# A decoder layer on one core: self attention with the values as the stationary operand and another order of its batch, cross attention with its second projection a batch ahead and its inputs turned sooner

## The chip, the cores and the metric

The kernel runs on one core of a Trainium2 chip, as one program. Its time is the device time of the launch in microseconds (us). Five engines work beside each other and wait for one another by semaphores: TensorE (PE; its weight loads are the row PEld), VectorE (DVE), ScalarE (ACT), GpSimd (POOL) and SyncE (SP), which here only issues transfers. The median of three runs before the change is 3563.93 us (3561.48 to 3564.22). The profiled execution took 3558.03 us, and its span from first to last instruction is 3556.3 us.

## The reference

Sixteen sequences of 256 rows and 512 columns pass through one decoder layer in float32:

```python
def _L0_attn_ref(x, ...):            # 16 heads of 32
    xn = (x - mu) * rsqrt(var + LN_EPS) * ln_gamma + ln_beta
    q, k, v = heads(xn @ Wq + bq), heads(xn @ Wk + bk), heads(xn @ Wv + bv)
    q, k = apply_rope(q), apply_rope(k)
    probs = softmax(causal(q @ k.T / sqrt(32)))
    return x + (probs @ v) @ Wo + bo
def _L0_xattn_ref(query, key, value, ...):   # 16 heads of 64, |i - j| <= 128
    return (softmax(windowed(q @ k.T / 8)) @ v) @ Wo
x = layernorm(x + self_attention(x))
x = layernorm(x + cross_attention(x, ctx, ctx))
x = layernorm(x + experts(x))        # 2 of 8 experts per sequence
```

(Shortened; `causal` and `windowed` stand for the masks.)

## The kernel before, in words

Three stages follow one another, each over 16 batches: self attention, cross attention, experts. Every product is made of float32 operands split in a high part (fp32r) and a low part, the rest: `product3` (lines 45 to 50) is three matmuls, high by high, high by low and low by high. So whatever comes out of PSUM and is used again costs an ACT copy (the high part) and a DVE subtraction (the low part), and only the DVE step gives the PSUM bank back. The order of the steps is written out by hand for each engine (lists of steps; a prefix `n` is work for the next batch, `p` for the one before), and each engine runs its list strictly in order.

**Self attention** (lines 190 to 707). The lists `PE1`, `DVE1`, `ACT1`, `POOL1` (lines 96 to 107) give one batch. It has four groups `g` of four heads. Per group: `S` (line 663) makes the scores of four heads with 24 small matmuls into four banks; DVE adds the mask and takes the row maximum (line 532, two instructions per head); ACT takes the exponential in place (line 454, two per head); `T` (line 671) turns 12 blocks of 128x128, four to a bank, ACT and DVE split them into `pTh` and `pTl` (lines 459, 538); `O` multiplies by the values. In `values` (lines 608 to 634) the turned probabilities are the stationary operand and the values of one head the moving one, only 66 and 34 columns wide (high, low, and a column of ones whose product is the sum of the row): 24 matmuls to a group, two of them after each matmul of a dense step. A dense step (`nproj`, `nval`, `val`, `py`; lines 599 to 606, 686) is 12 matmuls of 512 columns: two projections of queries and two of keys, two of values, two of the output per batch. DVE takes the reciprocal of the sum and adds the halves (lines 518, 519), POOL divides (line 407), and `pot` (line 699) turns the result back, eight blocks to a batch, for the output projection `py` of the batch before. Other steps: `nz` (679) turns the normalised input, `nnorm` (508, DVE) normalises it after `nstat` (499, 502; POOL takes the root, 382 to 384), `nproj` goes through DVE (bias, 564) and POOL (rotation, 395 to 402) and is turned by `nturn` (693), four steps of four blocks. Four banks form the ring; a step waits until the step four places ahead of it has been freed by DVE (`Ring`, lines 164 to 184).

**Cross attention** (lines 835 to 1237). Eight pairs `m` of heads: `S(m)` (1171), `prj(m+1)` (24 matmuls of 256 columns, the queries and keys of the next pair), `V(m-1)` (1187, 1188; here the values already are stationary), a filler (`v`: part of the values; `xt`: turns the finished rows; `y(m-3)`: output projection, six matmuls of 512 columns, line 1208), then `T(m)` (1179), which waits for DVE (1081), ACT (1027) and POOL (980) to bring out the probabilities. `pair_pe`, `pair_act`, `pair_dve` (lines 718 to 757) write that order. `nx` turns the inputs of the next batch. At the end stand `nprj 0`, `V 7`, `nv 0`, `y 6`, `nS 0`, `nv 2`, `y 7`; DVE's last step is `end` (1123 to 1136: adds the residual, takes the statistics), POOL takes the root in the next batch (`deviation`, 988), DVE normalises in pair 1 (`norm`, 1119), and SP stores and loads `acc` again (926 to 945).

## Time and profile before

| what | us |
|---|---|
| median of 3 runs | 3563.93 |
| profiled execution | 3558.03 |
| its span | 3556.3 |
| PE busy | 3401.6 (96%) |
| weight loads busy | 3012.0 (85%) |
| DVE busy | 1824.4 (51%) |
| ACT busy | 1601.9 (45%) |
| POOL busy | 1239.1 (35%) |

The busy time of PE is not its peak: a matmul's duration holds its latency, and neighbours overlap. What a matmul costs is read from the distance of two starts in the timeline. In the timeline, a row merges neighbours of one kind and gives their count behind an x.

### The profile page before, as it was taken

The numbers are of one execution on the slowest core, as the hardware profiler recorded it, in microseconds if no ns is written. First come the engines' busy times: TensorE is split into PE (matmuls) and PEld (weight loads), VectorE is DVE, ScalarE is ACT, GpSimd is POOL, SyncE is SP. The second block draws the span as 40 slices with busy tenths as digits, with TensorE's granted clock in tenths as the row PEclk, the third lists the DMA queues.
The fourth block names the chain that finished last, engine by engine and source line by source line (L and its number), as shares of the span: only waits on it lengthen the run. The fifth ranks groups of instructions, "written<-read, shape, count | busy, mean of one in ns | idle before, by whom it ended". The sixth has DMA issues, their size and how long they took to land. (4 is left out here: it accounts for less than half of the span.)

```text
span 3556.3 us, 71258 instructions
## 1 busy us (share of the span) xinstructions
PE 3401.6 (96%) x23735; PEld 3012.0 (85%) x23735; DVE 1824.4 (51%) x4570; ACT 1601.9 (45%) x3722; POOL 1239.1 (35%) x1743
## 2 busy tenths in 40 slices
PE   6999999998999999999999969999999999999997
PEld 5888888886888888888888759899998988988987
DVE  5777777775766566666666532422224343334331
ACT  2444444444666556665666532322224343334331
POOL 3555555552444444444444401121112122122111
PEclk8999999997999999999999979999999999999999
DMA  2000010003110100110001031411114431313321
GB/s 85 25 35 29 24 35 35 35 30 136 37 42 29 41 31 34 41 41 29 35 35 36 19 138 53 147 53 53 49 51 147 147 140 60 127 71 142 106 90 43
DMA packets 97810, 225.86 MB, mean 64 GB/s; under 512 B 7776, under 2 KB 8032, under 8 KB 97760
## 3 DMA queue, kind: packets, MB, share of 16 engines
q1 hardware_dynamic: 83936, 174.89, 13.8%
q0 software_dynamic: 13824, 50.34, 3.9%
q8 instruction: 27, 0.44, 0.1%
q14 instruction: 23, 0.19, 0.0%
HBM read 165.40 MB, written 59.80 MB: 63 GB/s over the span
## 5 line engine op out<-in xcount | busy, mean ns | idle before, releaser
L1567 ACT ACTIVATE e_hf<-e_H,e_b1cur 128x256 f32<-128x256 f32 x512 | 215.4, 473 | 901.4 <-PE e_H L50 900.9
L48 PE MATMUL e_H<-e_xh,e_w1h 128*128 128x256 f32 x2048 | 581.0, 284 | 26.1 <-DVE e_w1l L1624 13.1
L1630 DVE TENSOR_TENSOR e_hl<-e_hf,e_hh 128x512 fp32r<-128x512 f32 x256 | 165.6, 689 | 833.5 <-ACT e_hh L1573 833.5
L49 PE MATMUL e_H<-e_xl,e_w1h 128*128 128x256 f32 x2048 | 580.8, 284 | 0.0
L50 PE MATMUL e_H<-e_xh,e_w1l 128*128 128x256 f32 x2048 | 580.8, 284 | 0.0
L48 PEld LDWEIGHTS e_H<-e_xh,e_w1h 128*128 128x128 f32 x2048 | 394.0, 192 | 34.0 <-issue 16.0
L48 PE MATMUL e_Y<-e_w2h,e_hh 128*128 128x512 f32 x1024 | 400.2, 391 | 4.0 <-DVE e_hl L1630 3.5
L49 PE MATMUL e_Y<-e_w2l,e_hh 128*128 128x512 f32 x1024 | 399.9, 391 | 0.0
L50 PE MATMUL e_Y<-e_w2h,e_hl 128*128 128x512 f32 x1024 | 398.3, 389 | 0.0
L49 PEld LDWEIGHTS e_H<-e_xl,e_w1h 128*128 128x128 f32 x2048 | 394.0, 192 | 4.6
L50 PEld LDWEIGHTS e_H<-e_xh,e_w1l 128*128 128x128 f32 x2048 | 394.0, 192 | 0.0
L1027 ACT ACTIVATE c_probs<-c_probs,c_negmax 128x256 f32<-128x256 f32 x512 | 255.7, 500 | 167.2 <-DVE c_negmax L1081 167.2
L48 PE MATMUL c_R<-c_inTh,c_wh 128*128 128x256 f32 x1024 | 302.0, 295 | 3.6 <-DVE c_inTl L1104 2.0
L50 PE MATMUL c_R<-c_inTh,c_wl 128*128 128x256 f32 x1024 | 290.5, 284 | 0.0
L49 PE MATMUL c_R<-c_inTl,c_wh 128*128 128x256 f32 x1024 | 290.4, 284 | 0.0
L977 POOL TENSOR_TENSOR c_rsum<-c_sums,c_minus 128x2 f32<-128x2 f32 x256 | 179.1, 700 | 257.7 <-ACT c_probs L1027 257.7
L454 ACT ACTIVATE a_probs<-a_probs,a_negmax 128x128 f32<-128x128 f32 (+1 forms) x512 | 185.2, 445 | 175.3 <-DVE a_negmax L532 175.3
L980 POOL TENSOR_SCALAR c_probs<-c_probs,c_rsum 128x256 f32<-128x256 f32 x512 | 241.0, 483 | 52.7 <-POOL c_rsum L977 52.7
L1528 POOL DMA_DIRECT2D x<-e_acc x32 | 23.7, 742 | 643.1 <-DVE e_mv L1675 643.1
L48 PEld LDWEIGHTS e_Y<-e_w2h,e_hh 128*128 128x128 f32 x1024 | 192.7, 188 | 41.2 <-DVE e_hl L1630 3.7
L50 PEld LDWEIGHTS e_Y<-e_w2h,e_hl 128*128 128x128 f32 x1024 | 192.3, 188 | 40.8
L49 PEld LDWEIGHTS e_Y<-e_w2l,e_hh 128*128 128x128 f32 x1024 | 192.7, 188 | 35.2
(208 smaller groups left out, 8558.1 us busy)
## 6 DMA issues: line engine op xcount, KB each, us to landing
e_raw<-in_L_ffn_W_dram SPq DMA_DIRECT2D x64, 1024.0 KB, 7.3
e_xraw<-x2T SPq DMA_DIRECT2D x32, 512.0 KB, 3.2
e_acc<-x POOLq DMA_DIRECT2D x32, 512.0 KB, 4.2
x<-e_acc POOLq DMA_DIRECT2D x32, 512.0 KB, 3.1
out_dram<-e_res POOLq DMA_DIRECT2D x32, 512.0 KB, 3.2
a_xs<-in_x_dram SPq DMA_DIRECT2D x17, 512.0 KB, 3.2
x<-c_acc SPq DMA_DIRECT2D x17, 512.0 KB, 2.8
x2T<-c_outT SPq DMA_DIRECT2D x17, 512.0 KB, 2.9
```

The lines of the kernel that those rows point to most:

```text
L48: pe.matmul(out, sh, mh, start=first, stop=False)
L49: pe.matmul(out, sh, ml, start=False, stop=False)
L50: return pe.matmul(out, sl, mh, start=False, stop=last)
L454: last = act.activation(probs[:, j, S_COL[t]], probs[:, j, S_COL[t]], ACT.Exp, scale=-1.0, bias=negmax[:, t, j:j + 1])
L977: pool.tensor_tensor(rsum[:, j, :], sums[:, j, :], minus[:, :], ALU.pow).then_inc(s["own_pool"], 1)
L980: last = pool.tensor_scalar(probs[j][:, t, :], probs[j][:, t, :], rsum[:, j, t:t + 1], 1.0, ALU.mult, ALU.mult)
L1027: last = act.activation(probs[j][:, t, :], probs[j][:, t, :], ACT.Exp, scale=-1.0, bias=negmax[:, j, t:t + 1], accum_out=sums[:, j, t:t + 1])
L1528: pool.dma_start(x2[b + 1].rearrange("(t p) d -> p t d", p=P), acc[:, :, :]).then_inc(s["acc_done"], 16)
L1567: last = act.activation(hf[j][:, a, :], H_ps[2 * (c % 2) + j][:, a * L:(a + 1) * L], ACT.Gelu, bias=b1cur[:, FT * c + 2 * j + a:FT * c + 2 ...
L1630: dve.tensor_tensor(hl[c % 2][:, 2 * j:2 * j + 2, :], hf[j][:, :, :], fp(hh[c % 2][:, 2 * j:2 * j + 2, :]), ALU.subtract).then_inc(s["h_lo ...
```

## The change

The self stage computes the products with the values the other way round. A tile `v[t]` of 160 columns per head and group holds zeros, the high part of one head and its low part, so that a window of 128 columns at `j * P` is a stationary operand with head `j`'s high columns at rows 32j and its low ones in the other half. The turned probabilities are the moving operand, 256 columns for the first block of keys and 128 for the second: 8 of each to a group, into one bank. The result comes out already turned. ACT moves the half with the low sums across partitions, DVE adds the halves and multiplies by the reciprocals, which ACT's accumulating exponentials (`accum_out`), a DVE step `rec` and two transposes on TensorE (`R`) bring into the same shape. The steps `pot`, `O` and POOL's division go; POOL gets the low part of the result, ACT gets `nnorm`, the order of all lists is new, and dense steps are no longer mixed with the products of the values. In cross attention the projection for pair 1 is made at the end of the batch before, the inputs are turned in pairs 6 and 7, the output projection is cut in halves, and the step `end` becomes `pend`, in pair 1 of the next batch.

```diff
-BLOCKS1 = [(0, 0, 0), (0, 1, 0), (0, 1, 1), (1, 0, 0),
-           (1, 1, 0), (1, 1, 1), (2, 1, 0), (2, 1, 1),
-           (2, 0, 0), (3, 0, 0), (3, 1, 0), (3, 1, 1)]
+BLOCKS1 = [(j, t, a) for j in range(4) for t in range(T) for a in range(t + 1)]
...
-PE1 = ([("S", 0), ("pO", 0), ("val", 1), ("pO", 1), ("nz", 0), ("nz", 1)] + turns_of(0) + [("pot", 0), ("pot", 1)]
-       + [("S", 1), ("nproj", 0), ("O", 0, 0), ("nproj", 1), ("O", 1, 0)] + turns_of(1) + [("py", 0)]
-       + [("S", 2), ("O", 0, 1), ("nproj", 2), ("O", 1, 1), ("nproj", 3)] + turns_of(2) + [("py", 1)]
-       + [("S", 3), ("O", 0, 2), ("nval", 0), ("O", 1, 2)] + [("nturn", i) for i in range(4)] + turns_of(3))
-DVE1 = ([("S", 0), ("pO", 0), ("val", 1), ("pO", 1), ("nz", 0), ("nz", 1)] + turns_of(0) + [("pot", 0), ("pot", 1)]
-        + [("S", 1), ("nproj", 0), ("O", 0, 0), ("nproj", 1), ("O", 1, 0)] + turns_of(1) + [("nstat", 2), ("py", 0)]
-        + [("S", 2), ("O", 0, 1), ("nproj", 2), ("O", 1, 1), ("nnorm", 2), ("nproj", 3)] + turns_of(2) + [("py", 1)]
-        + [("S", 3), ("pstat",), ("O", 0, 2), ("nval", 0), ("O", 1, 2), ("pnorm",)] + [("nturn", i) for i in range(4)] + turns_of(3))
-ACT1 = ([("S", 0), ("nz", 0), ("nz", 1), ("split", 0)] + turns_of(0) + [("split", 1), ("pot", 0), ("pot", 1), ("S", 1)] + turns_of(1)
-        + [("S", 2)] + turns_of(2) + [("S", 3)] + [("nturn", i) for i in range(4)] + turns_of(3))
-POOL1 = ([("pO", 0), ("pO", 1), ("split", 0), ("split", 1), ("base",), ("nproj", 0), ("nproj", 1), ("O", 0, 0), ("O", 1, 0), ("nstat", 2),
-          ("nproj", 2), ("O", 0, 1), ("O", 1, 1), ("nproj", 3), ("pstat",), ("O", 0, 2), ("O", 1, 2)])
-RING1 = ("nz", "nproj", "nval", "val", "nturn", "pO", "O", "T", "pot", "py")
+def parts_of(g, *js):
+    return [("S", g, j) for j in js]
+PE1 = ([("S", 0), ("val", 1), ("nz", 0), ("nz", 1), ("pV", 3), ("pR", 3), ("nproj", 0)] + turns_of(0)
+       + [("S", 1), ("py", 0), ("py", 1), ("V", 0), ("R", 0), ("nproj", 1)] + turns_of(1)
+       + [("S", 2), ("nproj", 2), ("V", 1), ("R", 1), ("nproj", 3)] + turns_of(2)
+       + [("S", 3), ("nturn", 0), ("nturn", 1), ("V", 2), ("R", 2), ("nturn", 2), ("nval", 0), ("nturn", 3)] + turns_of(3))
+DVE1 = (parts_of(0, 0, 2) + [("val", 1), ("nz", 0), ("nz", 1), ("pV", 3), ("pR", 3), ("nproj", 0), ("nstat", 2)] + turns_of(0)
+        + parts_of(1, 0, 2) + [("rec", 0), ("py", 0), ("py", 1), ("pstat",), ("V", 0), ("R", 0), ("nproj", 1)] + turns_of(1)
+        + parts_of(2, 0, 2) + [("rec", 1), ("nproj", 2), ("pnorm",), ("V", 1), ("R", 1), ("nproj", 3)] + turns_of(2)
+        + parts_of(3, 0) + [("nturn", 0), ("nturn", 1)] + parts_of(3, 2) + [("rec", 2), ("V", 2), ("R", 2), ("nturn", 2), ("nval", 0), ("nturn", 3)]
+        + turns_of(3) + [("rec", 3)])
+ACT1 = (parts_of(0, 0, 1) + [("nz", 0), ("nz", 1)] + parts_of(0, 2) + [("pV", 3)] + parts_of(0, 3) + [("split", 0), ("pohi", 3), ("split", 1)] + turns_of(0)
+        + [("nnorm", 2)] + parts_of(1, 0, 1, 2) + [("V", 0)] + parts_of(1, 3) + [("ohi", 0)] + turns_of(1)
+        + parts_of(2, 0, 1, 2) + [("V", 1)] + parts_of(2, 3) + [("ohi", 1)] + turns_of(2)
+        + [("nturn", 0), ("nturn", 1)] + parts_of(3, 0, 1) + [("V", 2), ("nturn", 2)] + parts_of(3, 2) + [("ohi", 2)] + parts_of(3, 3)
+        + [("nturn", 3)] + turns_of(3))
+POOL1 = [("base",), ("pohi", 3), ("split", 0), ("split", 1), ("nstat", 2), ("nproj", 0), ("pstat",), ("ohi", 0), ("nproj", 1), ("nproj", 2),
+         ("ohi", 1), ("nproj", 3), ("ohi", 2)]
+RING1 = {"nz": 1, "nproj": 1, "nval": 1, "val": 1, "nturn": 1, "pV": 1, "V": 1, "pR": 1, "R": 1, "T": 1, "py": 2}
...
+                pool.memset(fp(v[t][:, :, :]), 0.0)
...
+                stand(pool, s["own_pool"], own.next(), s["stood"])
+                pool.tensor_tensor(shift[:, 1, :], shift[:, 0, :], rstd[:, 0, :], ALU.mult).then_inc(s["rstd_ready"], 1)
...
-                    elif kind == "O":
-                        divide(ring.freed(step), step[1], step[2])
...
+                        each = vfull[t][:, :].rearrange("p (g j d) -> p g j d", g=QUADS, j=4)
+                        high = head_parts(v[t])[:, :, :, 0:D1]
+                        for to, js in ((head_parts(v[t])[:, :, 0:2, 2 * D1:3 * D1], slice(0, 2)),
+                                       (head_parts(v[t])[:, :, 1:3, 3 * D1:4 * D1], slice(2, 4))):
+                            last = pool.tensor_tensor(to, each[:, :, js, :], fp(high[:, :, js, :]), ALU.subtract)
...
+                    elif kind in ("ohi", "pohi"):
+                        n, g = group_no(b, step), step[1]
+                        pool.wait_ge(s["o_hi"], n + 1)
+                        pool.tensor_tensor(oTl[:, g, :], o[g % 2][:, :], fp(oTh[:, g, :]), ALU.subtract).then_inc(s["o_lo"], 1)
...
+                        act.wait_ge(s["max_ready"], 4 * (QUADS * b + g) + j + 1)
+                        for t in range(T):
+                            last = act.activation(probs[:, j, S_COL[t]], probs[:, j, S_COL[t]], ACT.Exp, scale=-1.0, bias=negmax[:, t, j:j + 1],
+                                                  accum_out=sums[:, g % 2, t, j:j + 1])
+                        last.then_inc(s["exp_done"], 1)
...
+                    elif kind == "nnorm":
+                        act.wait_ge(s["rstd_ready"], b + 3 if step[1] == 2 else step[1] + 1)
+                        for t in range(T):
+                            last = act.activation(xs[:, t, :], xs[:, t, :], ACT.Identity, scale=rstd[:, 0, t:t + 1], bias=shift[:, 1, t:t + 1])
+                        last.then_inc(s["z_ready"], 1)
...
+                        for i in range(2):
+                            last = act.activation(low_o[high_rows[i], :], ps[high_rows[1 - i], i * L:(i + 1) * L], ACT.Copy)
...
+                        act.activation(oTh[:, g, :], o[g % 2][:, :], ACT.Copy).then_inc(s["o_hi"], 1)
...
+                    elif kind == "rec":
+                        g = step[1]
+                        dve.wait_ge(s["exp_done"], 4 * (QUADS * b + g) + 4)
+                        own_step(own, dve.reciprocal(rsum[:, :, :], sums[:, g % 2, :, :]))
+                        dve.tensor_copy(rec[:, g % 2, :, :, :], rsum[:, :, :].unsqueeze(3).to_broadcast([P, T, 4, D1])).then_inc(s["rec_ready"], 1)
...
+                        for i in range(2):
+                            h = high_rows[i]
+                            last = dve.tensor_tensor(o[g % 2][h, :], ps[h, i * L:(i + 1) * L], low_o[h, :], ALU.add)
...
+                        dve.tensor_tensor(o[g % 2][:, :], o[g % 2][:, :], ps[:, 0:L], ALU.mult).then_inc(s["r_dve"], 1)
...
-                    elif kind == "nnorm":
...
-                    to = banks[t][:, j * 2 * WIDE:(j + 1) * 2 * WIDE]
-                    if low:
-                        last = pe.matmul(to[:, 0:WIDE], pTl[g % 2][:, block_no, :], v[a][:, h, 0:WIDE], start=False, stop=a == t)
-                    else:
-                        last = pe.matmul(to[:, 0:2 * WIDE - 2], pTh[g % 2][:, block_no, :], v[a][:, h, 0:2 * WIDE - 2], start=a == 0, stop=False)
+            def values(ps, step):
+                g = step[1]
+                for j in range(4):
+                    to = ps[:, j // 2 * L:(j // 2 + 1) * L]
+                    for a in range(T):
+                        blocks = slice(BLOCKS1.index((j, a, a)) if a else BLOCKS1.index((j, 0, 0)), BLOCKS1.index((j, T - 1, a)) + 1)
+                        for n, pT in enumerate((pTh, pTl)):
+                            last = pe.matmul(to[:, a * P:L], v[a][:, g, j * P:(j + 1) * P], pT[g % 2][:, blocks, :],
+                                             start=(j % 2, a, n) == (0, 0, 0), stop=(j % 2, a, n) == (1, T - 1, 1))
+                return last
...
+                            pe.wait_ge(s["o_lo"], QUADS * b)
-                    elif kind == "pot":
-                        t = step[1]
...
+                    elif kind in ("V", "pV"):
+                        g = step[1]
+                        pe.wait_ge(s["r_dve"], ring.freed(("T", g, UNITS1 - 1)) if kind == "V" else uses_before(b) + RBANKS)
+                        if g == 0:
+                            pe.wait_ge(s["v_lo"], T * (b + 1))
+                        values(ps, step).then_inc(s["r_ready"], 1)
+                    elif kind in ("R", "pR"):
+                        g = step[1]
+                        pe.wait_ge(s["rec_ready"], group_no(b, step) + 1)
+                        for t in range(T):
+                            last = pe.transpose(ps[:, t * P:(t + 1) * P], rec[:, g % 2, t, :, :].rearrange("p j d -> p (j d)"), ident[:, :])
...
+FILL2 = {1: [("v", 1)], 2: [("v", 3)], 3: [("xt", 0)] + ys(0), 4: [("xt", 1)] + ys(1), 5: ys(2) + [("y", 3, 0)], 6: [("y", 3, 1), ("y", 4, 0)]}
-    steps = [("S", m)] if m else []
     if m == PAIRS - 1:
-    steps += [("y", m - 3)] if m >= 3 else []
-    steps += [("nx", 0)] if m == PAIRS - 2 else []
+        return [("S", m), ("nx", 2), ("y", 4, 1), ("nx", 3), ("y", 5, 0), ("V", m - 1), ("y", 5, 1)]
+    steps = [("S", m), ("prj", m + 1)] + ([("nx", 0), ("nx", 1)] if m == PAIRS - 2 else []) + [("V", m - 1)] + FILL2[m] if m else []
...
-PE2 += [("nprj", 0), ("V", 7), ("nv", 0), ("y", 6), ("nS", 0), ("nv", 2), ("y", 7)]
-FIRST_PE2 = [("nx", j) for j in range(4)] + [("nprj", 0), ("nv", 0), ("nS", 0), ("nv", 2)]
+PE2 += [("nprj", 0), ("T", 7, 0), ("T", 7, 1), ("nv", 0), ("V", 7)] + ys(6) + [("nS", 0), ("nv", 2), ("nprj", 1)] + ys(7)
+FIRST_PE2 = [("nx", j) for j in range(4)] + [("nprj", 0), ("nv", 0), ("nS", 0), ("nv", 2), ("nprj", 1)]
...
 ACT2 = [st for m in range(PAIRS) for st in pair_act(m)]
-ACT2 += [("nprj", 0), ("V", 7), ("nv", 0), ("outhi", 7), ("nS", 0), ("nv", 2)]
+ACT2 += [("nprj", 0), ("T", 7, 0), ("T", 7, 1), ("nv", 0), ("V", 7), ("outhi", 7), ("nS", 0), ("nv", 2), ("nprj", 1)]
...
+        return [("T", 0, 0)]
+    steps = [("S", m), ("T", m - 1, 1)] + {1: [("pend", 0)], 2: [("norm", 0)]}.get(m, [])
+    if m == PAIRS - 1:
+        return steps + [("nx", 2), ("nx", 3), ("V", m - 1)]
+    early = [("nx", 0), ("nx", 1)] if m == PAIRS - 2 else []
+    return steps + [("prj", m + 1)] + early + [("V", m - 1)] + EXTRA2.get(m, []) + [("T", m, 0)]
...
-DVE2 += [("T", 7, 1), ("nprj", 0), ("V", 7), ("nv", 0), ("nS", 0), ("nv", 2), ("end", 0)]
+DVE2 += [("nprj", 0), ("T", 7, 0), ("T", 7, 1), ("nv", 0), ("V", 7), ("nS", 0), ("nv", 2), ("nprj", 1)]
...
-                    elif follows:
+                    if m == 1 and follows:
                         deviation(b - 1, own)
...
-                    elif kind == "end":
-                        dve.wait_ge(s["acc_in"], 16 * (b + 1))
-                        dve.wait_ge(s["y_ready"], b + 1)
+                    elif kind in ("end", "pend"):
+                        done = b + (kind == "end")
+                        dve.wait_ge(s["acc_in"], 16 * done)
+                        dve.wait_ge(s["y_ready"], done)
                         for t in range(T):
                             last = dve.tensor_tensor(acc[:, t, :], Y_ps[t][:, :], acc[:, t, :], ALU.add)
...
                     elif kind == "y":
+                        t = step[2]
+                        q = slice(t * P, (t + 1) * P)
+                        last = product3(pe, Y_ps[t][:, :], (oTh[i % 3][:, q], oTl[i % 3][:, q]), (wh[3][:, i, :], wl[3][:, i, :]),
+                                        i == 0, i == PAIRS - 1)
+                        if step == ("y", PAIRS - 1, T - 1):
                             last.then_inc(s["y_ready"], 1)
```

## Rows read from the trace of the kernel before

**Rows 1.** Stretches: one batch of self, one of cross attention, then the experts.

```profile
core 0: us, PE busy (x) PEld busy (x) DVE busy (x) ACT busy (x) POOL busy (x), PEclk, DMA share, GB/s
406.25:455.68 49.43, 47.94 (x371) 40.21 (x370) 36.36 (x120) 23.16 (x54) 27.14 (x31) 1.00 0.09 32
1417.14:1490.24 73.10, 72.11 (x538) 64.28 (x537) 44.56 (x123) 44.04 (x122) 32.84 (x59) 1.00 0.10 36
2075.00:3556.00 1481.00, 1441.46 (x9216) 1315.61 (x9216) 484.74 (x607) 498.25 (x864) 271.82 (x285) 0.99 0.27 95
```

**Rows 2.** Waits of TensorE in the fourteen like batches of self attention (total, times, longest).

```profile
PE a_R L671 <- DVE a_qkl L576: 12.6, 14, 0.9
```

**Rows 3.** Timeline of TensorE, self attention: start, length in us, what.

```profile
412.16 0.40 PE L606 MATMUL a_R<-a_wh,a_zh 128*128 128x512 f32 x1
...
414.26 0.40 PE L606 MATMUL a_R<-a_wh,a_zh 128*128 128x512 f32 x1
...
414.63 0.47 PE L606 MATMUL a_R<-a_wl,a_zh 128*128 128x512 f32 x1
...
419.20 0.48 PE L606 MATMUL a_R<-a_wh,a_zl 128*128 128x512 f32 x1
...
419.65 1.62 PE L671 MATMUL a_R<-ident,a_probs 128*128 128x128 f32 x12
421.03 0.48 PE L606 MATMUL a_R<-a_wh,a_oTh 128*128 128x512 f32 x1
...
424.00 0.33 PE L663 MATMUL a_S<-a_qkh 32*128 32x128 f32 x4
...
424.89 0.50 PE L606 MATMUL a_R<-a_wh,a_zh 128*128 128x512 f32 x1
...
433.26 1.47 PE L671 MATMUL a_R<-ident,a_probs 128*128 128x128 f32 x12
```

**Rows 4.** Timeline of TensorE, last batch: 24 products with values stand alone between these.

```profile
815.51 0.30 PE L632 MATMUL a_R<-a_v,a_pTh 128*128 128x66 f32 x1
...
818.21 1.91 PE L671 MATMUL a_R<-ident,a_probs 128*128 128x128 f32 x12
```

**Rows 5.** Timeline of TensorE, cross attention: first of eight products with values, next step.

```profile
1407.63 0.28 PE L1187 MATMUL c_R<-c_pTh,c_v 128*128 128x256 f32 x1
...
1408.59 0.40 PE L48 MATMUL c_R<-c_wh,c_inTh 128*128 128x512 f32 x1
```

**Rows 6.** Timeline of VectorE, self attention: low halves; eight maxima, then statistics.

```profile
434.53 1.89 DVE L538 TENSOR_TENSOR a_pTl<-a_R,a_pTh 128x512 fp32r<-128x512 f32 x3
...
438.77 0.29 DVE L532 CUSTOM_DVE_ANT_0 a_probs<-a_S,a_mask 128x128 f32<-128x128 f32 x1 [0.38 <-PE a_S L663]
...
441.00 1.28 DVE L499 BATCH_NORM_STATS2 a_bn<-a_acc 128x6 f32<-128x512 f32 x2
```

**Rows 7.** Line 508 on VectorE: count, ns min/median/max of one.

```profile
L508 DVE TENSOR_SCALAR a_xs<-a_xs,a_mv,a_rstd x34: 542/1074/1434, 29.2 to 778.7; 128x512 f32<-128x512 f32 x34
L508 DVE TENSOR_SCALAR a_acc<-a_acc,a_mv,a_rstd x32: 537/546/627, 148.7 to 851.8; 128x512 f32<-128x512 f32 x32
```

**Rows 8.** Timeline of ScalarE: eight exponentials of self attention; accumulating ones of cross attention.

```profile
439.45 2.89 ACT L454 ACTIVATE a_probs<-a_probs,a_negmax 128x128 f32<-128x128 f32 x8 [3.97 <-DVE a_negmax L532]
...
1406.95 0.19 ACT L1027 ACTIVATION_READ_ACCUMULATOR c_probs<-c_probs,c_negmax 128x1 f32 x1
1407.04 0.50 ACT L1027 ACTIVATE c_probs<-c_probs,c_negmax 128x256 f32<-128x256 f32 x1
```

**Rows 9.** GpSimd's memset at line 967: count, ns, start.

```profile
L967 POOL MEMSET c_acc<- x1: 951/951/951, 856.0 to 856.0; 128x1024 f32 x1
```

**Rows 10.** Waits of the weight loads, cross attention, fifteen batches (total, times, longest).

```profile
PEld c_R L1179 <- POOL c_probs L980: 11.6, 28, 0.5
PEld c_S L1171 <- DVE c_qkl L1092: 10.9, 14, 0.8
PEld c_R L48 <- DVE c_inTl L1104: 5.0, 15, 0.3
```

**Rows 11.** Timeline of TensorE at one of those waits, cross attention.

```profile
1393.61 1.04 PE L1179 MATMUL c_R<-ident,c_probs 128*128 128x128 f32 x8
1395.19 0.39 PE L1171 MATMUL c_S<-c_qkh 64*128 64x256 f32 x2 [0.54 <-DVE c_qkl L1092]
```

More of the change, by code:

```diff
@@ L110 @@
+POOL1 = [("base",), ("pohi", 3), ("split", 0), ("split", 1), ("nstat", 2), ("nproj", 0), ("pstat",), ("ohi", 0), ("nproj", 1), ("nproj", 2),
+         ("ohi", 1), ("nproj", 3), ("ohi", 2)]
+RING1 = {"nz": 1, "nproj": 1, "nval": 1, "val": 1, "nturn": 1, "pV": 1, "V": 1, "pR": 1, "R": 1, "T": 1, "py": 2}
 RBANKS = 4
 FIRST_PE1 = ([("nz", 0), ("nz", 1)] + [("nproj", i) for i in range(4)] + [("nval", 0)] + [("nturn", i) for i in range(4)])
-FIRST_DVE1 = [("nstat", 0), ("nnorm", 0), ("nz", 0), ("nz", 1), ("nproj", 0), ("nproj", 1), ("nproj", 2), ("nproj", 3), ("nval", 0),
-              ("nstat", 1), ("nnorm", 1)] + [("nturn", i) for i in range(4)]
@@ L114 @@
-FIRST_ACT1 = [("nz", 0), ("nz", 1)] + [("nturn", i) for i in range(4)]
+FIRST_DVE1 = [("nstat", 0), ("nz", 0), ("nz", 1), ("nproj", 0), ("nproj", 1), ("nproj", 2), ("nproj", 3), ("nval", 0),
+              ("nstat", 1)] + [("nturn", i) for i in range(4)]
+FIRST_ACT1 = [("nnorm", 0), ("nz", 0), ("nz", 1), ("nnorm", 1)] + [("nturn", i) for i in range(4)]
 FIRST_POOL1 = [("nstat", 0)] + [("nproj", i) for i in range(4)] + [("nstat", 1)]
@@ L158, in turned_back @@
     return uses_before(b) - ring_uses(order[order.index(("nturn", 3)) + 1:])
-OUTS1 = [(t, j, a, low) for t in range(T) for j in range(4) for a in range(t + 1) for low in range(2)]
 class Ring:
@@ L182, in freed @@
     def freed(self, step):
-        return self.use(step) + RBANKS
+        return self.use(step) + RING1[step[0]] - 1 + RBANKS
 assert USES_BODY % RBANKS == 0
@@ L529, in body @@
                         stand(dve, s["s_ready"], QUADS * b + g + 1, s["stood"])
-                        for j in range(4):
+                        for j in range(step[2], step[2] + 2):
                             for t in range(T):
@@ L547, in body @@
                         statistics(own, 0, xs, s["stat"])
-                    elif kind == "nnorm":
-                        norm(0, xs, b + 3 if step[1] == 2 else step[1] + 1, "z_ready")
                     elif kind == "pstat":
@@ L636, in body @@
             def body(b, order):
                 ring = Ring(b)
-                along = {}
-                for n, step in enumerate(order):
-                    if step[0] in ("O", "pO") and step[1] == 0:
-                        along[step] = order[n + 1] if order[n + 1][0] != step[0] else None
                 for step in order:
                     kind = step[0]
-                    if step in along.values() or kind in ("O", "pO") and step[1] == 1:
-                        continue
-                    if kind in ("O", "pO"):
-                        values(b, ring, step, along[step])
-                        continue
```

220 lines of the change are left out of this document (94 added, 126 removed).

## The prediction

> **What bounds the kernel now.** I read first the view of stretches. In all three stages TensorE is busy over 97% of the time at a granted clock of 0.99 to 1.00, that is at the upper of its two levels (2.4 GHz), and no other engine is above 74% [rows 1]. The experts (1481 us) are not touched by the change. What counts is the length of one batch: 49.43 us in self attention and 73.10 us in cross attention [rows 1], fourteen and about fifteen times over. Busy time of pipelined matmuls hides gaps, so I read next what TensorE waits for: in self attention 0.9 us a batch before one turning step [rows 2], in cross attention short waits of its weight loads [rows 10]. The timeline then gives each kind of work its price, as the distance of starts.
>
> **Prices of TensorE.** A dense matmul of 512 columns: nine in 2.10 us, 0.233 each [rows 3]. With two products of values behind each: ten rounds in 4.57 us, so the pair costs 0.457 - 0.233 = 0.224 and one product 0.112 [rows 3]. Alone, 24 of them take 2.70 us, 0.1125 each [rows 4]: 34 or 66 columns cost the same, so it is the load of 128 stationary columns that sets the pace. Stationary values with 256 moving columns: eight in 0.96 us, 0.120 each [rows 5]. A group's twelve turned blocks take 1.38 us, 0.115 each, the scores 0.89 us, and a dense step of twelve 2.97 us, 0.17 above its matmuls: the price of changing from one kind of step to another [rows 3].
>
> **Self attention, TensorE's work.** Per batch before: 96 dense matmuls 22.4, 96 products of values 10.7, four T 5.5, four S 3.6, 32 other turnings (nz 8, nturn 16, pot 8) 3.7: 45.9 us. The rest to 49.43 is 3.5 us of waits and changes. After: the 96 products become 64, of which 32 have 256 columns (0.120) and 32 have 128. For the latter no row exists with this shape; the bounds are 0.112 (34 columns, same weight load) and 0.120 (256 columns), and I take the lower, since the load is the same: together 7.4 us. The eight pot turnings go, eight of R come. Sum 42.6 us, **3.3 us less per batch**. The Trainium skill's page "TensorE: Matmul & The Clock Gate", section "Back-to-back issue gap", gives about 81 ns per matmul of 128 columns with its load; by it the sum would be 1.0 us a batch lower, 14 us in all. No row here has such a short distance between full weight loads, and the rows go before the page.
>
> **Self attention, what waits.** The rest after is changes of step, ten a batch now that dense steps and products are no longer mixed: 1.7 us. Then the new waits, from the hand-written lists. VectorE's prices: three low halves 1.89 us, ending 3.16 us after T starts (433.26 to 436.42) [rows 3, 6]; eight maxima (one group) 2.23 us [rows 6]. In group 3 VectorE must do, before `rec 2`: the lows of T 2, two heads' maxima 1.12, two nturn lows 1.26, two more heads 1.12. `rec` itself is new: a tiny reciprocal, a wait for itself and a copy of 256 elements. The nearest rows are line 508 on 512 elements: 0.54 us free, up to 1.43 us beside GpSimd [rows 7]. I take 0.75 us for the whole step. So `rec 2` ends 3.16 + 1.12 + 1.26 + 1.12 + 0.75 = 7.4 us after T 2 started. TensorE is at R 2, which waits for it, after T 1.38, S 0.89, eight turnings 0.92 and V 1.86 + 0.17: 5.2 us. **Wait: 2.2 us**; queued behind R 2 are nturn 2, nval, nturn 3 and T 3. Two smaller ones. At the head of the batch S waits for the low part of nturn 3, and `nproj 0` for that of nz 1, behind rec 3, 2.23 us of maxima and val in VectorE's queue: 0.6. In group 1, V 0 needs the bank of py 0, which VectorE frees after nstat (1.28 and more [rows 6]), three lows, maxima and rec 0, 8.4 us after T 0 starts, where TensorE arrives at 8.1: 0.4 with the wait for itself. The old wait before T 3 [rows 2] goes, as nturn is spread. Sum of the rest: 1.7 + 3.2 = 4.9 against 3.5. **Net -3.3 + 1.4 = -1.9 us per batch, -27 us over fourteen.**
>
> Beside other work: ScalarE. Eight exponentials take 2.89 us; an accumulating one is followed by a read whose start the next one follows by 0.09 [rows 8], so 0.75 us more per group. With nnorm (two, about 0.6 each), the move of low sums and the copy of the result it comes to some 31 us of 47, against 23.16 before [rows 1]. In the tightest group (2) scores to last exponential take about 6.5 us and TensorE does 8.0 us between S and T, so it hides; if that cover of 1.5 us were gone, each us more would count fourteen times. nnorm waits on ScalarE for GpSimd's root with the exponentials of group 1 queued behind it; two dense py steps (5.8 us) cover them. GpSimd loses eight divisions and gains four lows; it stays near 60%. SP's transfers keep their order.
>
> Once only: GpSimd's memset of both value tiles, 2560 columns each, stands before the first root. At 951 ns per 1024 [rows 9] that is 4.8 us, less some idle time: **+4 us** (bounds 0 and 5). First and last batch: 0, with 3 us to both sides.
>
> **Cross attention.** TensorE's matmuls are the same, so only waits can go. The weight loads wait 11.6 us for GpSimd before T, 10.9 us for the query and key lows before S, 5.0 us for input lows before nprj [rows 10]: 27.5 us in fifteen batches, 1.83 each. One of them, in the timeline: T 0 starts at 1393.61, the following S only 1.58 later, held by `c_qkl` [rows 11]; prj 1 was made right before T 0. After, prj 1 is followed by y 7 before T 0 (1.4 us more), T 5 has half a y step more ahead of it (0.7), T 7 has nprj 0 (2.9), V 6 another half y, and nprj finds its inputs turned long before. All five waits are shorter than the added distance. What comes: `pend` puts about 3 us (two additions, two statistics and a wait) ahead of prj 2 in VectorE's queue; prj 2's low ends 7.2 us after S 1, its user S 2 comes at 8.6. `norm` and GpSimd's root move a pair on, xt is in pair 3, still behind. I charge 0.2 us a batch. **-24 us.** y halves cost no more changes than before.
>
> **Sum** against the profiled execution, 3558.0: -27 + 4 - 24 = -47, 3511. The median of the runs is 5.9 us above that execution (0.17%), so the forecast for the median is 3563.9 - 47 = **3517 us**. This kernel's measurement tells about 0.2%, 7 us, from no change.
>
> **Rivals.**
> (A) VectorE keeps up, and no new wait appears in self attention. The batch is 42.6 + 1.7 = 44.3, -5.1 each, -71; cross -27; +4: 3470. For it: VectorE has 36.36 us in a batch of 49.43 [rows 1], a small surplus of order could hide 2 us. Against it: `rec 2` is behind 4.6 us of queue whatever the durations.
> (B) Slower. `rec`'s copy stands behind GpSimd's instructions in all four groups: line 508's a_xs took 1.07 at the median and 1.43 at most where its twin on a_acc took 0.546 [rows 7], and GpSimd's instructions are over 1.2 us long. If each copy ends 1.1 us later and each delay reaches TensorE, a batch is 47.5 + 4.4 = 51.9, +2.5, +35 over fourteen; with +4 and -24: +15, 3579. It decides from 3.4 us of such delay a batch on. The same mechanism is a rule of the Trainium skill, page "SBUF — State Buffer", section "Who interferes with whom": a VectorE copy takes the port pair that it shares with GpSimd and waits until GpSimd's instruction has ended; by that rule, rows 7 agree. Against it: groups 1 and 2 have about 1 us of slack at R, and in group 3 GpSimd should be idle when rec 2 comes.
> (C) Cross attention gives nothing: `pend` and the later root hold pairs 1 and 2 by as much as the others gain (1.8 us a batch). -27 + 4 = -23: 3541.
>
> **How the numbers follow.** Forecast 0.52 (own range 3500 to 3532), A 0.20, C 0.18, B 0.10. The range takes A and C with their bounds: 3466 to 3550. Faster by over 0.2% are the forecast, A and most of C: 0.86. C's upper part gives 0.06 within 0.2%, B gives slower 0.08.
>
> **What would show it.** Right: in self attention a batch of about 47.5 us, its transposed reciprocals (R of group 2) waiting about 2 us for VectorE's copy once a batch, products of 128 columns 0.112 apart, the wait of T for `a_qkl` gone; in cross attention a batch of about 71.5 us with the three waits of rows 10 near zero. Wrong: a batch of 44 or 52 in self attention, ScalarE named as TensorE's releaser there, or 73 in cross attention.

## The result, and the profile after

The changed kernel takes **3511.0 us** (median of four runs, 3509.3 to 3514.7) against 3562.7 for the kernel before beside it: a ratio of 0.986 (95% interval 0.984 to 0.987), 51.7 us less. Forecast were 3517 us, -47, and a range of 3466 to 3550. The total was right; the terms for the start, the finish and cross attention were not, and a mechanism that it did not have turned up. The profiled execution is the slowest of the four (3514.7, span 3512.9).

The same stretches as in [rows 1], of the changed kernel: two batches of self attention, one of cross attention, then the experts.

```profile
core 0: us, PE busy (x) PEld busy (x) DVE busy (x) ACT busy (x) POOL busy (x), PEclk, DMA share, GB/s
402.30:449.80 47.50, 44.93 (x337) 38.09 (x336) 37.12 (x121) 31.15 (x100) 27.48 (x31) 0.96 0.10 33
544.70:590.60 45.90, 43.35 (x338) 36.89 (x337) 37.05 (x121) 31.11 (x100) 27.50 (x31) 1.00 0.10 34
1266.00:1337.20 71.20, 71.20 (x538) 64.13 (x537) 44.13 (x123) 44.08 (x123) 33.05 (x59) 1.00 0.11 37
1990.00:3512.90 1522.90, 1453.71 (x9263) 1325.65 (x9261) 496.21 (x646) 500.76 (x871) 276.15 (x300) 0.98 0.27 95
```

The batch of self attention is 47.5 us as forecast, but two of the fourteen are 45.9, and these alone have the full clock: the mean of 0.96 in the others is the first sign that something besides waiting costs time. What TensorE waits for in self attention (beside [rows 2]; total, times, longest), and, last line, its weight loads in thirteen batches of cross attention (beside [rows 10]):

```profile
PE a_R L715 <- DVE a_rec L566: 26.9, 14, 2.0
PE a_S L673 <- DVE a_qkl L615: 6.4, 14, 0.5
PE a_R L651 <- DVE a_pTl L570: 5.3, 3, 1.8
PE a_R L681 <- ACT a_probs L478: 4.7, 5, 1.1
PE a_R L641 <- POOL a_oTl L452: 3.3, 2, 3.2
```

```profile
PEld c_S L1195 <- issue: 20.0, 104, 0.4
```

R 2 waits 2.0 us for `a_rec` once a batch (forecast 2.2), the scores 0.5. In these batches of cross attention none of the waits of rows 10 is left; what stays ("issue": the profile names nothing that was waited for) has 17.0 us in the kernel before. The timeline of TensorE around R 2:

```profile
436.30 0.27 PE L651 MATMUL a_R<-a_pTl,a_v 128*128 128x128 f32 x1
438.58 0.41 PE L715 MATMUL a_R<-ident,a_rec 128*128 128x128 f32 x2 [2.01 <-DVE a_rec L566]
438.83 0.82 PE L703 MATMUL a_R<-ident,a_turned 128*128 128x128 f32 x4
439.30 0.77 PE L641 MATMUL a_R<-a_wh,a_zh 128*128 128x512 f32 x1
439.87 0.63 PE L641 MATMUL a_R<-a_wl,a_zh 128*128 128x512 f32 x1
...
442.43 0.44 PE L641 MATMUL a_R<-a_wl,a_zh 128*128 128x512 f32 x1
...
443.64 0.60 PE L703 MATMUL a_R<-ident,a_turned 128*128 128x128 f32 x4
```

After the wait the dense matmuls of nval are 0.43 apart instead of 0.233, until 442.43. The view of stretches gives the clock before and behind 438.6:

```profile
435.00:438.60 3.60, 1.59 (x16) 1.48 (x14) 3.45 (x19) 2.89 (x11) 2.44 (x3) 1.00 0.13 51
438.60:442.00 3.40, 3.40 (x12) 2.79 (x13) 1.70 (x4) 2.31 (x9) 0.46 (x1) 0.57 0.00 0
```

The granted clock falls to its lower level, 1.2 GHz, for about 3.4 us. So nval takes 4.34 us (439.30 to 443.64) instead of the 2.9 of a dense step at the upper level: with what the steps beside it lose, **1.4 to 1.6 us behind a wait of 2.0**. It falls in twelve of the fourteen batches; the other two, in which R 2 waits 2.0 us as well, are the short ones. Before, the clock stayed up over the whole loop.

Where the span went, in us, from the starts of the first input turnings (line 679 before, 689 after) and of the first and last matmul of cross attention:

| stretch | before | changed | difference | forecast |
|---|---|---|---|---|
| to the first input turning | 30.4 | 34.0 | +3.6 | +4 |
| to the second | 36.8 | 40.2 | +3.4 | 0 |
| batch 0 | 42.6 | 44.8 | +2.2 | 0 |
| thirteen batches | 642.2 | 613.9 | -28.3 | -25 |
| 14, 15 and the finish | 103.7 | 106.9 | +3.2 | -2 |
| cross attention | 1193.6 | 1162.3 | -31.3 | -24 |
| routing and experts | 1506.8 | 1510.6 | +3.8 | 0 |

The last line is unchanged code; it took 1507 to 1512 in the profiles of all the runs below, so its +3.8 is scatter. The differences sum to -43.4, which is that of the two profiled spans; the medians differ by more, because the execution profiled before (3558.0) was faster than its median and the one profiled after slower.

### The profile page after: what moved, and what is told of

It reads as the page before. It is cut to its first block and busy times, and to the rows that moved or that the text cites. A ratio compares the mean times of both kernels' runs of the same rounds, so it can differ in the third digit from the quotient of the medians.

```text
span 3512.9 us, 71265 instructions
## 1 busy us (share of the span) xinstructions
PE 3338.2 (95%) x23223; PEld 2975.0 (85%) x23223; DVE 1827.0 (52%) x4568; ACT 1729.3 (49%) x4428; POOL 1253.6 (36%) x1745
## 5 line engine op out<-in xcount | busy, mean ns | idle before, releaser
L478 ACT ACTIVATE a_probs<-a_probs,a_negmax 128x128 f32<-128x128 f32 (+1 forms) x512 | 226.6, 445 | 71.7 <-DVE a_negmax L559 70.5
```

Source lines behind the costliest of these rows:

```text
L478: last = act.activation(probs[:, j, S_COL[t]], probs[:, j, S_COL[t]], ACT.Exp, scale=-1.0, bias=negmax[:, t, j:j + 1], accum_out=sums[:, g ...
```

## The experiments

All times are medians; each ratio is against runs of the kernel before on the same chip (3560.8 to 3562.7). My theory: rec 2, late in VectorE's list, causes the wait of R 2, and the wait brings the fall of the clock. The rivals: the fall has another cause, or VectorE's queue holds group 3 wherever rec 2 stands.

**rec2_early.** rec 2 where its inputs are there.

```diff
-        + [...] + turns_of(2)
+        + [...] + turns_of(2) + [("rec", 2)]
-  ... parts_of(3, 2) + [("rec", 2), ("V", 2), ...
+  ... parts_of(3, 2) + [("V", 2), ...
```

> Only the place of rec 2 in VectorE's list differs from the changed kernel: it stands right behind the low halves of T 2, ahead of group 3's maxima. Theory (rec 2 late in VectorE's list makes R 2 wait 2.0 us, and that wait is what the fall of the granted clock to 1.2 GHz during the nval step follows, another 1.4 us in most batches): the wait for a_rec goes (26.9 us over fourteen batches before), the clock stays up in the self attention loop, the batch goes from 47.4 to about 44.0, the whole to 3511 - 28 - 18 = about 3465. Rival 1 (the fall has nothing to do with the wait): the wait goes, the fall stays in most batches, batch about 45.5, whole about 3483. Rival 2 (VectorE is what holds group 3, the wait only moves to a later step, as to the scores of nturn 3's low or T 3): batch above 46.5, whole above 3500.

3474.0 us, ratio 0.976 (0.974 to 0.978): **37 us less than the changed kernel** (35 by the ratios) from one moved step. One batch, and TensorE's waits in the loop:

```profile
427.00:471.60 44.60, 43.59 (x337) 36.89 (x336) 37.44 (x121) 31.24 (x99) 27.48 (x31) 1.00 0.10 35
```

```profile
PE a_R L703 <- DVE a_qkl L615: 6.8, 13, 0.5
PE a_S L673 <- DVE a_qkl L615: 5.6, 13, 0.4
```

The wait for `a_rec` is gone and the clock is at 1.00. Of 2.0 us of wait, 0.5 came back: nturn 2 now waits for its bank, which the low half of nturn 0 frees behind rec 2. Batch 44.57: 2.9 less than 47.47, namely 2.0 - 0.5 + 1.4 of clock. Both rivals fall; 45.5 us a batch or more was theirs.

**rec2_thrice.** More of the same delay.

```diff
+                        if g == 2:
+                            for more in extra:
+                                dve.tensor_copy(more[:, :, :, :], rsum[:, :, :].unsqueeze(3).to_broadcast([P, T, 4, D1]))
                         dve.tensor_copy(rec[:, g % 2, :, :, :], ...
```

> Before group 2's reciprocal copy, VectorE makes two more copies of the same size into unused tiles, once a batch: it puts some 1.1 us (two times the 0.5 to 0.6 of one copy) more on R 2's wait, and changes nothing else. Theory: wait 2.0 -> about 3.1 us, the batch longer by about 1.1, and the fall of the clock now follows in all batches and lasts no shorter: two batches of 45.9 become long as well, so 14 x 1.1 + 2 x 1.4 = +18, whole about 3529. Rival (the wait is covered by something else, or the fall is independent): +15 or less, and the two short batches stay 1.5 us shorter than the others.

3520.6 us, ratio 0.989 (0.987 to 0.990): +9.6 instead of +18, because two copies cost 0.4 us, not 1.1. By its number (+15 or less) that would be the rival; what it also needed, two batches that stay short, is not there.

```profile
439.25 0.49 DVE L569 COPY a_extra<-a_rsum 128x256 f32<-128x256 f32 x2
439.66 0.28 DVE L570 COPY a_rec<-a_rsum 128x256 f32<-128x256 f32 x1
```

```profile
PE a_R L719 <- DVE a_rec L570: 31.4, 13, 2.4
```

The wait grew by 0.4 and so did the batch (47.47 to 47.85), one for one. Now the clock fell in all fourteen batches, and no short one is left. The mechanism held, my size for the copy did not.

**rec2_middle.** Half of the wait.

```diff
-  ... parts_of(3, 0) + [("nturn", 0), ("nturn", 1)] + parts_of(3, 2) + [("rec", 2), ("V", 2), ...
+  ... parts_of(3, 0) + [("nturn", 0), ("nturn", 1), ("rec", 2)] + parts_of(3, 2) + [("V", 2), ...
```

> rec 2 stands between group 3's two lows of nturn and its second two heads' maxima: 1.12 us of VectorE's queue earlier than in the changed kernel, later than in rec2_early. R 2 should wait 2.0 - 1.1 = 0.9 us, and the wait of nturn 2 (0.5 us in rec2_early) should be gone or covered. What the granted clock does after a shorter wait is what this run asks. If the fall needs about the whole of the 2.0 us: no falls, batch 44.57 + 0.9 - 0.5 = about 45.0, whole about 3474 + 6 = 3480. If any wait here is enough (the fall follows the wait whatever its length): falls in most batches, batch about 46.4, whole about 3499.

3481.3 us, ratio 0.978 (0.976 to 0.979).

```profile
PE a_R L715 <- DVE a_rec L566: 16.3, 13, 1.3
PE a_S L673 <- DVE a_qkl L615: 6.0, 13, 0.5
```

The wait is 1.25 us, nturn 2's is gone, and the clock does not fall once in the loop: batch 45.13. So 0.75 us more of wait (to 2.0) cost 2.34 us a batch. Here a wait of 1.25 costs about itself, one of 2.0 costs 3.4 to 3.6 in the batches with a fall.

**rec1_late.** A wait of another step, on top of rec2_early: is it the place or the wait?

```diff
-  ... parts_of(2, 0, 2) + [("rec", 1), ("nproj", 2), ("pnorm",), ("V", 1), ("R", 1), ...
+  ... parts_of(2, 0, 2) + [("nproj", 2), ("pnorm",), ("V", 1), ("rec", 1), ("R", 1), ...
```

> rec2_early (no wait for a_rec, no fall of the clock in the loop, batch 44.57), with rec 1 moved behind V 1 in VectorE's list: R 1 then waits in group 2 for VectorE's sum of V 1 and the copy. In rec2_early's trace V 1 ends on TensorE at 452.98 and VectorE's sum at 455.2; with rec of 0.5 us that makes a wait of about 2.7 us at R 1, once a batch, with the dense nproj 3 behind it. Theory (a wait of 2 us or more at any place of the batch is followed by the fall of the granted clock): falls in nearly all batches, behind R 1, batch 44.57 + 2.7 + 1.5 = about 48.8, whole about 3474 + 59 = 3533. Rival (the fall belonged to the place, group 3 with its turnings before the wait): no falls, batch 47.3, whole 3512.

3547.4 us, ratio 0.996 (0.995 to 0.998): 73 us more than rec2_early.

```profile
441.42 0.66 PE L715 MATMUL a_R<-ident,a_rec 128*128 128x128 f32 x2 [2.68 <-DVE a_rec L566]
441.73 0.78 PE L641 MATMUL a_R<-a_wh,a_zh 128*128 128x512 f32 x1
442.30 0.63 PE L641 MATMUL a_R<-a_wl,a_zh 128*128 128x512 f32 x1
```

```profile
412.60:462.60 50.00, 46.38 (x337) 38.90 (x336) 37.63 (x121) 31.22 (x99) 27.50 (x31) 0.93 0.09 31
462.60:511.60 49.00, 45.30 (x337) 38.05 (x336) 37.74 (x121) 31.26 (x99) 27.47 (x31) 0.97 0.09 32
```

The wait is the foreseen 2.7 and the slow matmuls stand right behind it, in group 2. Two early batches took the same wait without a fall, and 47.6 and 47.4 us, 44.57 + 2.7 and little else; from then on they alternate between 50.0 (low clock for 6.8 us) and 49.0 (3.4 us), so I had the fall too small (48.8 and 3533 were expected). The fall follows the wait, not the place.

**r2_late.** The wait covered instead of shortened: rec 2 stays late, TensorE does other work first.

```diff
 PE1 and DVE1
-  ... ("V", 2), ("R", 2), ("nturn", 2), ("nval", 0), ("nturn", 3)]
+  ... ("V", 2), ("nturn", 2), ("nval", 0), ("R", 2), ("nturn", 3)]
 ACT1
-  ... [("V", 2), ("nturn", 2)] + parts_of(3, 2) + [("ohi", 2)] + parts_of(3, 3) + [("nturn", 3)]
+  ... [("V", 2), ("nturn", 2)] + parts_of(3, 2, 3) + [("ohi", 2), ("nturn", 3)]
```

> The changed kernel with R 2 behind nturn 2 and nval in all lists (and ScalarE's ohi 2 one step later): rec 2 comes just as late as before, but 3.4 us of TensorE's work stand between V 2 and R 2. Theory (the wait itself is the cost, and it can be covered instead of shortened): no wait for a_rec, no falls in the loop, batch between 44.6 and 45.5, whole 3474 to 3485. Rival (VectorE's queue in group 3 is the bound, whatever is put before R 2): batch stays above 46.5.

3471.3 us, ratio 0.974 (0.973 to 0.976), batch 44.50, both just under what I expected, no fall in the loop, no wait for `a_rec`; this wait came in its place:

```profile
PE a_S L673 <- DVE a_qkl L615: 15.1, 13, 1.2
```

**self_only, cross_only.** One half of the change each: the functions and lists of the other stage are those of the kernel before.

```diff
 self_only: lines 728 to 1282 (cross attention)
-  as changed
+  as before
 cross_only: lines 73 to 727 (self attention)
-  as changed
+  as before
```

> Self attention of the changed kernel, cross attention of the kernel before. By the stages of the two profiles self attention gained 15.9 us (start of the first input turning in cross attention 855.8 -> 839.9) and cross attention 31.3. If the two parts are independent: 3563 - 16 to 20 = 3543 to 3547. If the order of self attention also changed what cross attention or the experts take (code loading, clock): outside of this by more than 5 us. My forecast's own terms (-27 + 4) would give 3540.

> Self attention of the kernel before, cross attention of the changed kernel. Independent parts: 3563 - 31 = 3532, batch of cross attention 71.2 as in the changed kernel. My forecast's term (-24) would give 3539; rival C of the forecast (pend gives back what the others gain) 3563.

3542.2 us, ratio 0.995 (0.993 to 0.996), and 3532.0, ratio 0.992 (0.990 to 0.993): -18.7 and -29.0, together -47.7 against -51.7 for both; each difference has an interval of about 6 us to both sides, so nothing speaks against their being additive. In the traces the stretches agree with those of the table: cross attention 1163.6 in cross_only, to the first matmul of cross attention 839.7 in self_only.

**prj1_back, end_back, both_back.** Parts of the change in cross attention undone: the second projection back in its own batch, the sums and statistics back at the batch's end, and both. The diff shows the lists of TensorE and VectorE; ScalarE's list and the order in which the weights are loaded follow in prj1_back, GpSimd's root is a pair earlier in end_back.

```diff
 prj1_back
-PE2 += [...] + ys(6) + [("nS", 0), ("nv", 2), ("nprj", 1)] + ys(7)
+PE2 += [...] + ys(6) + [("nS", 0), ("nv", 2)] + ys(7)
-  m == 0: [("T", 0, 0), ("T", 0, 1)]
+  m == 0: [("prj", 1), ("T", 0, 0), ("T", 0, 1)]
 end_back
-  {1: [("pend", 0)], 2: [("norm", 0)]}
+  {1: [("norm", 0)]}
-DVE2 += [..., ("nS", 0), ("nv", 2), ("nprj", 1)]
+DVE2 += [..., ("nS", 0), ("nv", 2), ("nprj", 1), ("end", 0)]
```

> The changed kernel with the second projection of cross attention back in its own batch (before T 0), all else of the change kept. Theory of my forecast (T 0 and S 1 waited because prj 1 stood right before T 0 with 1.6 us to S 1): S 1's wait for c_qkl, 0.7 us a batch, and a part of T 0's wait for GpSimd come back, the batch goes from 71.19 to between 71.9 and 72.5, whole 3511 + 11 to 20 = 3522 to 3531. Rival (the gain comes from inputs turned sooner and the y halves): batch stays within 0.2 of 71.2.

> The changed kernel with the additions and statistics of a batch (pend) at the batch's end again (end), norm and GpSimd's root a pair earlier as before. Rival C of my forecast said that pend gives back what the others gain: then the batch would fall well below 71.19. My forecast charged the new places with 0.2 us a batch. With end at the batch's end VectorE waits there for y 7, which now ends last on TensorE, with the maxima of the next S and prj's low queued behind it: I expect a wait of about 1 us before T 0 or S 1, batch 71.5 to 72.5, whole 3515 to 3530. If the batch stays at 71.2: the place of pend is worth nothing.

> end_back and prj1_back together: of the change in cross attention only the y halves, T 7 behind nprj 0 and the inputs turned sooner remain. Alone, undoing pend cost 1.34 us a batch (72.53) and undoing prj 1 ahead 0.60 (71.79), against 71.19; before was 73.11. If the two add and the rest is worth nothing: 73.1, whole 3511 + 15 x 1.94 = 3540. If the rest of the order (T 7, inputs) gives what my forecast gave it (about 0.7 us a batch): 72.4, whole 3529. If they overlap: below that.

3519.6 us (0.988, 0.987 to 0.990), 3532.7 (0.992, 0.991 to 0.994) and 3523.8 (0.989, 0.987 to 0.991). The batch of cross attention is steadier than any median: 71.79, 72.53 and 71.76, against 71.19 changed and 73.11 before. The waits that came back in thirteen batches, first of prj1_back, then of end_back:

```profile
PEld c_S L1195 <- DVE c_qkl L1115: 10.1, 13, 0.8
```

```profile
PEld c_R L1211 <- DVE c_pTl L1111: 13.4, 13, 1.1
PEld c_R L1203 <- POOL c_probs L1003: 3.4, 13, 0.3
```

Undoing the second projection alone brings back the 0.8 us wait of rows 10 and 0.60 us of batch (I had expected 0.7 or more, with a part of T 0's wait, which stays away). With it undone, the place of the statistics is worth nothing (71.76 and 71.79). With it in place, end at the batch's end costs 1.34 us, because VectorE does it ahead of T 0's low halves; the wait is at V 0 (line 1211), not at T 0 or S 1 as I expected. VectorE's timeline in end_back:

```profile
1297.19 1.29 DVE L1151 TENSOR_TENSOR c_acc<-c_Y,c_acc 128x512 f32<-128x512 f32 x2
1298.51 1.29 DVE L1155 BATCH_NORM_STATS2 c_bn<-c_acc 128x6 f32<-128x512 f32 x2
...
1300.51 0.69 DVE L1111 TENSOR_TENSOR c_pTl<-c_R,c_pTh 128x512 fp32r<-128x512 f32 x1 [0.32 <-issue]
```

So the two belong together: 0.57 as a pair, and the projection ahead without pend would have been a loss of 0.77. The larger part, 73.11 - 71.76 = 1.35 us, is the rest: T 7 later, inputs sooner, y in halves. That my three numbers do not add (I expected 73.1 or 72.4 from both_back) is this interaction.

**early_and_start.** rec2_early, and in the prologue the memset behind the first root, nnorm 1 behind the nturns.

```diff
-            for t in range(T):
-                pool.memset(fp(v[t][:, :, :]), 0.0)
...
                         shifted(own)
+                        if isinstance(b, int) and b == -1 and step[1] == 0:
+                            for t in range(T):
+                                pool.memset(fp(v[t][:, :, :]), 0.0)
-FIRST_ACT1 = [("nnorm", 0), ("nz", 0), ("nz", 1), ("nnorm", 1)] + [("nturn", i) for i in range(4)]
+FIRST_ACT1 = [("nnorm", 0), ("nz", 0), ("nz", 1)] + [("nturn", i) for i in range(4)] + [("nnorm", 1)]
```

> rec2_early and two moves in the start: GpSimd's memset of the value tiles (4.4 us in rec2_early's trace) stands behind the first root instead of before it, and ScalarE's nnorm 1 behind the four nturns instead of before them. Theory of my forecast (the memset delays the first root by most of its length): the first input turning starts at 31.2 to 31.6 instead of 34.2 us, since the first statistics are there at 28.0 (trace of before) and the root could start only at 30.8; the rest of the distance to before (30.4) is the added shift steps and ScalarE's slower nnorm. Second: if nnorm 1 holds the nturns up, the distance from the first to the second input turning, 39.4 against 36.8 before, falls by up to 1.5 us. Whole 3474 - 3 to 4.5 = about 3470. Rival: the granted clock, low from 35 to 52 us in both, or the waits for GpSimd's turning set the start's end, then nothing is gained.

**3467.2 us**, ratio 0.974 (0.972 to 0.975), the lowest measured. GpSimd and then ScalarE in the changed kernel:

```profile
26.13 4.40 POOL L396 MEMSET a_v<- 128x2560 f32 x2 [23.88 <-POOLq L223]
30.61 0.25 POOL L435 TENSOR_SCALAR a_shift<-a_mv 128x2 f32<-128x2 f32 x1
```

```profile
63.02 1.52 ACT L492 ACTIVATE a_xs<-a_xs,a_shift,a_rstd 128x512 f32<-128x512 f32 x2 [26.41 <-POOL a_shift L409]
64.44 2.03 ACT L498 ACTIVATE a_qkh<-a_R 128x512 fp32r<-128x512 f32 x4
```

and in early_and_start:

```profile
28.21 0.25 POOL L432 TENSOR_SCALAR a_shift<-a_mv 128x2 f32<-128x2 f32 x1 [25.97 <-DVE a_mv L540]
```

```profile
51.86 1.09 ACT L498 ACTIVATE a_qkh<-a_R 128x512 fp32r<-128x512 f32 x2 [17.66 <-PE a_R L703]
...
60.26 1.52 ACT L492 ACTIVATE a_xs<-a_xs,a_shift,a_rstd 128x512 f32<-128x512 f32 x2
```

Against rec2_early, the first input turning starts at 31.6 instead of 34.2 and the distance to the second is 35.9 instead of 39.4: ScalarE stood 26.4 us before nnorm 1 with the turnings, copied from 51.9 on here, queued behind it. Batch 0 took 1.5 us longer here (43.0 against 41.5), with a granted clock of 0.92 over it against 1.00; whether the moves brought that is not shown. So cross attention begins 3.7 us sooner than in rec2_early. Of the 6.8 between the medians that is what the traces give to the start; cross attention and the experts, unchanged code, were 0.9 and 1.2 us shorter as well.

**r2_last_and_start.** An attempt to beat it: r2_late with nturn 3 before R 2 on TensorE and VectorE and before ohi 2 on ScalarE, and the start of early_and_start.

```diff
 PE1 and DVE1
-  ... ("V", 2), ("R", 2), ("nturn", 2), ("nval", 0), ("nturn", 3)]
+  ... ("V", 2), ("nturn", 2), ("nval", 0), ("nturn", 3), ("R", 2)]
 ACT1
-  ... [("V", 2), ("nturn", 2)] + parts_of(3, 2) + [("ohi", 2)] + parts_of(3, 3) + [("nturn", 3)]
+  ... [("V", 2), ("nturn", 2)] + parts_of(3, 2, 3) + [("nturn", 3), ("ohi", 2)]
```

> What the runs so far point to: r2_late with nturn 3 ahead of R 2 on TensorE and VectorE and ahead of ohi 2 on ScalarE, and the two moves of early_and_start in the prologue. In r2_late's trace the scores of group 0 wait 1.2 us a batch for nturn 3's low half, because ScalarE's copy of nturn 3 (468.00) stands behind ohi 2, which waits for VectorE's R 2; TensorE had turned it by 467.0. With the copy first I expect it at 467.2 and the wait down to 0.3: batch 44.50 - 0.9 = about 43.6. The start gave 6.8 us (3474.0 to 3467.2). Whole 3471.3 - 13 - 6.8 = about 3452. Rival (ScalarE's exponentials of the last two heads hold nturn 3's copy as long as ohi 2 did, or T 3 now waits behind ohi 2): batch stays at 44.3 to 44.5, whole about 3464.

3471.5 us, ratio 0.975 (0.974 to 0.976), batch 44.90: a miss, above the rival's 44.3 to 44.5 and 3464 too. The wait of the scores is gone, and others stand in its place:

```profile
PE a_R L641 <- DVE a_zl L597: 8.2, 12, 0.7
PE a_R L681 <- DVE a_qkl L615: 4.2, 13, 0.3
```

They give 1.0 us a batch, no more than r2_late's 1.2. The waits of the weight loads show the loss: those of line 673 fell from 24.6 us in thirteen batches to 11.8, while 11.0 us came at line 641 and 8.0 at line 681, 0.46 us a batch more in sum, for a batch that is 0.40 longer.

## Why the forecast was right, and where not

**The total: in part luck.** By the table the start and batch 0 cost 9.2 us instead of 4, the other batches and the finish gave 25.1 instead of 27, cross attention gave 31.3 instead of 24. The errors nearly cancel. The ones inside the batch do so too, as the following shows.

**TensorE's work in self attention: right.** 42.6 us and 1.7 for changes of step would be 44.3; rec2_early has 44.57 with 1.0 us of waits in it, r2_late 44.50 with 1.2, so the changes cost about 0.9 us, not 1.7. Rival A's batch of 44.3 and its 3470 are thus close to what the new order gives once rec stands right, but not for its reason: it had no new wait and 1.7 for the changes, where rec2_early has 1.0 of waits and 0.9 or so for the changes. Four products of values took what I gave them, 0.46 us, but not in the way I thought. Starts in the changed kernel's timeline:

```profile
435.04 0.33 PE L651 MATMUL a_R<-a_pTh,a_v 128*128 128x256 f32 x1
435.21 0.28 PE L651 MATMUL a_R<-a_pTl,a_v 128*128 128x256 f32 x1
435.33 0.22 PE L651 MATMUL a_R<-a_pTh,a_v 128*128 128x128 f32 x1
435.39 0.27 PE L651 MATMUL a_R<-a_pTl,a_v 128*128 128x128 f32 x1
435.50 0.33 PE L651 MATMUL a_R<-a_pTh,a_v 128*128 128x256 f32 x1
```

Two of 256 columns take 0.29, two of 128 take 0.17, 0.085 each; I had 0.24 and 0.224. The Trainium skill, "TensorE: Matmul & The Clock Gate", section "Back-to-back issue gap", gives about 81 ns for 128 columns: the trace agrees for these (0.085), but the 256-column ones beside them are slower than 0.120 (0.145), so the sum by the rows was the better one.

**R 2's wait: right,** 2.0 for 2.2. TensorE stood ready at 436.57, 5.25 us after T 2 started (5.2 forecast), and rec 2 ended on VectorE at 438.43, 7.1 us after (7.4 forecast): the queue ahead of it was 0.2 shorter, and rec took 0.63 us instead of 0.75. Its copy takes 0.294 us; the price came from a row on twice the elements.

```profile
L566 DVE COPY a_rec<-a_rsum x57: 293/294/578, 164.3 to 816.5; 128x256 f32<-128x256 f32 x57
```

**Rival B: the mechanism is there, once a batch, and not its price.** The long copies of that row are those of rec 0. In each of the fourteen like batches this one copy started while a GpSimd instruction ran and took 0.54 to 0.60 us; no other copy of theirs met one, and those took 0.29. One of them:

```profile
414.53 1.74 POOL L423 TENSOR_TENSOR a_turn_sin<-a_biased,a_rope 128x256 f32<-128x256 f32 x2
414.98 0.57 DVE L566 COPY a_rec<-a_rsum 128x256 f32<-128x256 f32 x1
```

The first of the two GpSimd instructions ended at 415.4, the copy 0.15 us later. The Trainium skill, "SBUF — State Buffer", section "Who interferes with whom", has a VectorE copy wait for the end of GpSimd's instruction; the trace agrees. That is 0.3 us a batch, at a place where TensorE does not wait; B needed 3.4 us. In rec2_early the moved copy of rec 2 meets GpSimd too and takes 0.72 to 0.78 us in each batch, which stands ahead of nturn 0's low half and so goes into the wait of 0.5 us at nturn 2.

**The clock: missing from the forecast.** "Sum of the rest: 1.7 + 3.2 = 4.9" came true at 4.9 by errors that cancel: the changes cost 0.9, V 0's wait (0.4) never came, and the other two waits were 2.4 us, not 2.8, which makes 3.3 and a batch of 45.9. The two batches without a fall have just that; in the others the clock gave the missing 1.6 back. This was luck, and I should have asked what the clock does behind a wait of 2 us.

**The start: the step that failed is "Once only".** For the memset I had +4, and the stretch grew by 3.6, but the memset's part is only the 2.4 to 2.6 us that early_and_start gave back. The other 1.2 are steps that the sum put at nothing: GpSimd's way from the statistics to the end of the root and shift is 1.72 us instead of 1.04, and the first nnorm takes 1.52 us on ScalarE instead of 1.00 on VectorE. "First and last batch: 0" was wrong: nnorm 1 on ScalarE, ahead of the nturns, held those for GpSimd's root. The stretch to the second input turning grew by 3.4 and came back to 35.9 in early_and_start, where the memset moved as well; which of the two moves gave how much of that was not tried apart, but the rows of ScalarE show the nturns waiting behind nnorm 1. Batch 0 (44.8 for 42.6) has R 2's wait of 1.95 us in it and 6.8 us at the lower clock; in rec2_early it has neither and takes 41.5. The finish also took about 5 us more than a fourteenth gain of 1.9 would leave. There stand the waits of lines 651, 681 and 641 in the list above, up to 3.2 us each, perhaps since no next batch's dense steps lie between; the waits are read from the trace, no run took them away.

**Cross attention: right mechanism, -29 to -31 for -24.** The vanished waits are the gain: one batch before had weight loads waiting 0.78, 0.47, 0.37, 0.33 and 0.13 us, 2.1 in sum, and the batch fell by 1.92. The last four, 1.3 us, are what both_back keeps (1.35). My 27.5 us (1.83 a batch) left out the smallest, and "I charge 0.2 us a batch" for pend should have been nothing; the sum thus had 1.6 a batch. What the stage gave above 15 x 1.92 = 28.8 us lies at its head: the first three distances between input turnings fell by 4.1, 2.3 and 2.2 us. Rival C is refuted by end_back: pend does not take gain away, it protects it.
